# Scores with the low part of k over 64 rows, two query blocks side by side; the weight copy in three parts; some moves issued by ACT

**Profiler page.** One profiled execution on the slowest core, in us unless ns is written; L12 is line 12 of the kernel. 1 busy time (PEld: TensorE's weight loads), 2 busy tenths in 40 slices (PEclk: granted clock), 3 DMA queues, 4 the chain that ended last, 5 costly groups with the idle time before them and its releaser, 6 DMA issues.

```text
span 1830.7 us, 25223 instructions
## 1 busy us (share of the span) xinstructions
PE 1724.0 (94%) x8513; PEld 1368.8 (75%) x8513; DVE 1150.3 (63%) x2082; ACT 1236.4 (68%) x2494; POOL 696.3 (38%) x500
## 2 busy tenths in 40 slices
PE   5799999999999999999999959899999999999997
PEld 3567767777777777767777747688888888888886
DVE  6677887887887887887887758434242433334142
ACT  3688888888888888888888858434344443434342
POOL 2576666676676667666667640000000000000000
PEclk8899999999999999999999989999999999999999
DMA  5544454454464464454464460600000000000000
GB/s 163 139 113 115 125 137 114 124 138 114 125 144 108 124 148 109 123 145 108 118 150 108 116 163 21 253 12 1 24 23 1 23 1 24 0 24 14 10 12 13
DMA packets 72337, 161.37 MB, mean 88 GB/s; under 512 B 18576, under 2 KB 32144, under 8 KB 70544
## 3 DMA queue, kind: packets, MB, share of 16 engines
q1 hardware_dynamic: 72208, 159.74, 33.8%
HBM read 50.61 MB, written 19.92 MB: 39 GB/s over the span
## 4 chain that ended last, share of the span: by engine, by line
PE 61%; SPq 15%; DVE 6%; DMA 6%; ACT 5%; issue 4%; POOL 3%; ACTq 0%; DVEq 0%
PE bank L1203 32%; SPq L413 8%; SPq L416 7%; PE ps_t L632 5%; PE ps_s L619 5%; PE ps_v L645 4%; PE ps_m L591 3%; PE bank_y L1203 3%; PE ps_v L646 3%; DMA xn<-x 3%; POOL hl L402 3%; DVE pt_lo L865 2%; PE ps_m L578 2%; DMA k_st<-hl 2%; ACT pt_hi L738 2%
## 5 line engine op out<-in xcount | busy, mean ns | idle before, releaser
L865 DVE TENSOR_TENSOR pt_lo<-ps_t,pt_hi 128x512 fp32r<-128x512 f32 x512 | 344.0, 685 | 144.7 <-ACT pt_hi L738 141.4
L738 ACT ACTIVATE pt_hi<-ps_t 128x512 fp32r<-128x512 f32 x512 | 298.6, 599 | 91.0 <-PE ps_t L632 62.6
L729 ACT ACTIVATE ex<-ps_s,negmax 128x512 f32<-128x512 f32 x512 | 348.0, 691 | 8.7 <-DVE negmax L859 8.0
L632 PE MATMUL ps_t<-ident,ex 128*128 128x128 f32 x2048 | 312.2, 275 | 12.1 <-DVE pt_lo L865 9.1
L632 PEld LDWEIGHTS ps_t<-ident,ex 128*128 128x128 f32 x2048 | 248.5, 141 | 91.5 <-DVE pt_lo L865 25.9
L859 DVE TENSOR_REDUCE negmax<-ps_s 128x2 f32<-128x1024 f32 x256 | 311.1, 1215 | 2.0 <-PE ps_s L619 2.0
L619 PE MATMUL ps_s<-k_st,q_st 128*128 128x512 f32 x1024 | 299.6, 415 | 2.7 <-DMA k_st<-v_st 2.7
L1309 ACT ACTIVATE whole<-bank,sc 128x512 f32<-128x512 f32 x128 | 88.1, 688 | 281.7 <-PE bank L1203 281.7
L645 PE MATMUL ps_v<-pt_hi,v_st 128*128 128x512 f32 x512 | 244.3, 477 | 23.1 <-DVE pt_lo L865 21.7
L402 POOL TENSOR_TENSOR hl<-rm,hl 128x1024 fp32r<-128x1024 f32 x61 | 146.7, 2404 | 233.4 <-ACT hl L761 233.4
L1203 PE MATMUL bank<-act_b,w_r 128*128 128x512 f32 x1024 | 233.4, 389 | 0.0
(11 more groups left out here) (151 smaller groups left out, 2410.0 us busy)
## 6 DMA issues: line engine op xcount, KB each, us to landing
k_st<-hl SPq DMA_DIRECT2D x496, 128.0 KB, 2.4
q_st<-hl SPq DMA_DIRECT2D x496, 64.0 KB, 2.0
w_dram<-wf SPq DMA_DIRECT2D x8, 1408.0 KB, 6.6
xn<-wf SPq DMA_DIRECT2D x16, 512.0 KB, 3.7
w_r<-w_dram SPq DMA_DIRECT2D x2, 4096.0 KB, 16.0
xn<-x SPq DMA_DIRECT2D x8, 512.0 KB, 7.4
xr<-x SPq DMA_DIRECT2D x8, 512.0 KB, 4.1
x_dram<-xr SPq DMA_DIRECT2D x8, 512.0 KB, 3.2
```

The costliest lines, as they stand in the source:

```text
L632: ins = nc.tensor.transpose(ps_t[:, kt % 2, t * P:(t + 1) * P], ex[:, h % 2, t, kt * P:(kt + 1) * P], ident[:])
L729: nc.scalar.activation(ex[:, h % 2, t, :], ps_s[:, t, :], ACT.Exp, bias=negmax[:, h % 2, t:t + 1], accum_out=rsum[:, h, t:t + 1]).then_inc ...
L738: nc.scalar.activation(pt_hi[:, kt % 2, :], ps_t[:, kt % 2, :], ACT.Copy).then_inc(pt_hi_done, 1)
L865: nc.vector.tensor_tensor(pt_lo[:, kt % 2, :], ps_t[:, kt % 2, :], pt_hi[:, kt % 2, :].bitcast(F32), ALU.subtract).then_inc(pt_lo_done, 1)
```

**Starting point.**

| | before |
|---|---|
| time, median of 3 runs | 1833.92 us (1832.92 to 1834.81) |
| profiled execution: its own time | 1832.61 us |
| its span | 1830.7 us |
| PE busy | 1724.0 us (94%) |
| PE weight loads busy | 1368.8 us (75%) |
| ACT busy | 1236.4 us (68%) |
| DVE busy | 1150.3 us (63%) |
| POOL busy | 696.3 us (38%) |
| score products on PE (line 619) | 1024, 299.6 us busy |
| moves `k_st<-hl` and `q_st<-hl` | 496 each, 2.4 and 2.0 us from issue to landing |
| copy `w_dram<-wf` | 8, 1408 KB each |

**Reference program.**

```python
q = rope((c_q @ w_up_q.T).reshape(b, s, 16, 64).transpose(0, 2, 1, 3))
k = rope((c_kv @ w_up_k.T).reshape(b, s, 16, 64).transpose(0, 2, 1, 3))
scores = einsum('bhqd,bhkd->bhqk', q, k) / 8
out = einsum('bhqk,bhkd->bhqd', softmax(scores), v)
x = layernorm(x + out @ w_out.T + residual)      # residual = x
x = layernorm(x + network(x))                    # the second stage of the kernel
```

**Patch.** The product with the low part of k is made with the high part of q alone, over 64 rows, so that the low x low term is no longer computed. A pair is now the blocks `pair` and `pair + 2`; for blocks 2 and 3 the parts of q stand the other way round (high in partitions 64 to 127), so the two 64-row products of a pair use different partition halves and write different banks. To lay this out, `hl` holds q as high and low parts in alternating pieces of 256, and the q moves into partitions 0 to 63 take two pieces. The copy of the weights is issued in three parts between the groups of moves, and in the prologue ACT issues the second half (e = 1) of the moves of k.

```diff
--- before.py
+++ after.py
@@ -374,6 +374,15 @@
             units = NG // 2 * b + (g // 2 + 1)
             return 16 * QK_READS * units if g % 2 else 16 * QK_READS * units - 16 * QK_READS
 
+        def part(parts, w, i):
+
+            if w:
+                return parts[:, :, i, :]
+            return parts.rearrange("p e a s -> p e (a s)").rearrange("p e (u a x) -> p e u a x", u=2, a=2)[:, :, :, i, :]
+
+        def whole_of(rows, w):
+            return rows if w else rows.rearrange("p e (u x) -> p e u x", u=2)
+
         def multiply(eng, ops, b, w, e, g):
 
 
@@ -399,22 +408,29 @@
         def rope_los(eng, ops, b, w, g):
 
             eng.wait_ge(rope_hi, 2 * NG * b + (2 * g + w + 1))
-            ops.tensor_tensor(hl[:, :, 1, :], rm[:, 0:2, :], hl[:, :, 0, :].bitcast(F32),
-                                    ALU.subtract).then_inc(rope_lo, 1)
+            ops.tensor_tensor(part(hl[:], w, 1), whole_of(rm[:, 0:2, :], w), part(hl[:], w, 0).bitcast(F32),
+                              ALU.subtract).then_inc(rope_lo, 1)
+
+        def move_parts(eng, w, slot, parts, j, which, signal):
+
+            for e in which:
+                for half in range(2):
+                    r0 = 64 * half + 32 * e
+                    rows = parts[32 * j:32 * j + 32, e].rearrange("r a s -> r (a s)").bitcast(F32)
+                    if w == 0 and half == 0:
+                        outer = rows.rearrange("r (n x) -> r n x", n=4)[:, 0:4:3, :]
+                        eng.dma_start(q_st[r0:r0 + 32, slot, :].rearrange("r (n x) -> r n x", n=2).bitcast(F32),
+                                      outer).then_inc(signal, 16)
+                    elif w == 0:
+                        eng.dma_start(q_st[r0:r0 + 32, slot, :].bitcast(F32),
+                                      rows[:, S // 2:S // 2 + S]).then_inc(signal, 16)
+                    else:
+                        eng.dma_start(k_st[r0:r0 + 32, slot].rearrange("r a s -> r (a s)").bitcast(F32),
+                                      rows).then_inc(signal, 16)
 
         def attention_sync(sp):
             def move_head(w, slot, parts, j, signal):
-
-                for e in range(2):
-                    for half in range(2):
-                        r0 = 64 * half + 32 * e
-                        rows = parts[32 * j:32 * j + 32, e].rearrange("r a s -> r (a s)").bitcast(F32)
-                        if w == 0:
-                            sp.dma_start(q_st[r0:r0 + 32, slot, :].bitcast(F32),
-                                         rows[:, half * S:(half + 1) * S]).then_inc(signal, 16)
-                        else:
-                            sp.dma_start(k_st[r0:r0 + 32, slot].rearrange("r a s -> r (a s)").bitcast(F32),
-                                         rows).then_inc(signal, 16)
+                move_parts(sp, w, slot, parts, j, range(2), signal)
 
             def moves(b, w, g):
 
@@ -451,14 +467,18 @@
                 move_head(0, 0, hl, 0, head_placed[0])
                 move_head(0, 1, hl, 1, head_placed[1])
                 sp.wait_ge(rope_lo, 2)
-                move_head(1, 0, hl_0, 0, head_placed[0])
-                move_head(1, 1, hl_0, 1, head_placed[1])
+                for j in (0, 1):
+                    move_parts(sp, 1, j, hl_0, j, (0,), head_placed[j])
                 for j in (2, 3):
                     move_head(0, j, hl, j, head_placed[j])
-                    move_head(1, j, hl_0, j, head_placed[j])
+                    move_parts(sp, 1, j, hl_0, j, (0,), head_placed[j])
                 sp.wait_ge(rope_lo, 3)
                 for j in range(GH):
                     move_head(0, GH + j, hl_1, j, placed[0][1])
+
+            def copy_w(b, i):
+                first, past = 1024 * i, min(1024 * i + 1024, WF_COLS // NB)
+                sp.dma_start(w_copy_v[b][:, first:past], wf_v[b][:, first:past]).then_inc(w_copied, 16)
 
             def load_w(parts):
                 for i in parts:
@@ -493,14 +513,16 @@
                 sp.dma_start(s3_sb[:], s3).then_inc(sc_loaded, 16)
 
             def body(b, first=False, last=False):
-                sp.dma_start(w_copy_v[b], wf_v[b]).then_inc(w_copied, 16)
                 if not first and not last:
 
                     sp.wait_ge(chunk_seen, LOOKS * b + 1)
                     load_xn(b + 1)
                 moves(b, 1, 1)
+                copy_w(b, 0)
                 moves(b, 0, 2)
+                copy_w(b, 1)
                 moves(b, 1, 2)
+                copy_w(b, 2)
                 moves(b, 0, 3)
                 if not first:
                     store_x1(b - 1)
@@ -523,7 +545,7 @@
 
             def load_weights():
 
-                sp.wait_ge(w_copied, 16 * NB)
+                sp.wait_ge(w_copied, 3 * 16 * NB)
 
                 sp.wait_ge(s_ready, 2 * H * NB)
                 load_w((0, 1, 2))
@@ -613,11 +635,13 @@
                     pe.wait_ge(exp_done, TT * H * b + TT * (h - 1) + 2 * pair + 2)
                 elif not (isinstance(b, int) and b == 0):
                     pe.wait_ge(exp_done, TT * H * b + (2 * pair - 2))
-                for i in range(2):
-                    t = 2 * pair + i
-                    for part in range(2):
-                        ins = nc.tensor.matmul(ps_s[:, t, :], q_st[:, slot, t * P:(t + 1) * P], k_st[:, slot, part, :],
-                                               start=part == 0, stop=part == 1)
+                for i, t in enumerate((pair, pair + 2)):
+                    nc.tensor.matmul(ps_s[:, 2 * pair + i, :], q_st[:, slot, t * P:(t + 1) * P], k_st[:, slot, 0, :],
+                                     start=True, stop=False)
+                for i, t in enumerate((pair, pair + 2)):
+                    r = 64 * i
+                    ins = nc.tensor.matmul(ps_s[:, 2 * pair + i, :], q_st[r:r + 64, slot, t * P:(t + 1) * P],
+                                           k_st[r:r + 64, slot, 1, :], start=False, stop=True)
                 ins.then_inc(s_ready, 1)
 
             def transposes(b, h, kt):
@@ -725,8 +749,9 @@
             def exps(b, h, pair):
 
                 act.wait_ge(max_done, 2 * H * b + (2 * h + pair + 1))
-                for t in (2 * pair, 2 * pair + 1):
-                    nc.scalar.activation(ex[:, h % 2, t, :], ps_s[:, t, :], ACT.Exp, bias=negmax[:, h % 2, t:t + 1],
+                for i, t in enumerate((pair, pair + 2)):
+                    n = 2 * pair + i
+                    nc.scalar.activation(ex[:, h % 2, t, :], ps_s[:, n, :], ACT.Exp, bias=negmax[:, h % 2, n:n + 1],
                                          accum_out=rsum[:, h, t:t + 1]).then_inc(exp_done, 1)
 
             def pt_his(b, h, kt):
@@ -758,7 +783,7 @@
                     act.wait_ge(placed[1][(g - 1) % 2], placed_by(b, g - 1))
                 elif not isinstance(b, int) or b > 0:
                     act.wait_ge(placed[1][1], 16 * QK_READS * (NG // 2 * b))
-                nc.scalar.activation(hl[:, :, 0, :], rm[:, 0:2, :], ACT.Copy).then_inc(rope_hi, 1)
+                nc.scalar.activation(part(hl[:], w, 0), whole_of(rm[:, 0:2, :], w), ACT.Copy).then_inc(rope_hi, 1)
 
             def misc(b, key):
                 what = key[0]
@@ -791,7 +816,7 @@
                     act.wait_ge(ready["c"], i + 1)
                     nc.scalar.activation(c_hi[:, i, :], ps_s[:, 2 + i, :], ACT.Copy).then_inc(c_hi_done, 1)
                 act.wait_ge(rope_add, 1)
-                nc.scalar.activation(hl[:, :, 0, :], rm[:, 0:2, :], ACT.Copy).then_inc(rope_hi, 1)
+                nc.scalar.activation(part(hl[:], 0, 0), whole_of(rm[:, 0:2, :], 0), ACT.Copy).then_inc(rope_hi, 1)
                 for t in range(TT):
                     if t == 2:
                         act.wait_ge(rope_add, 2)
@@ -801,8 +826,10 @@
                                          ACT.Copy).then_inc(v_hi_done, 1)
 
                 act.wait_ge(rope_lo, 2)
+                for j in range(GH):
+                    move_parts(nc.scalar, 1, j, hl_0, j, (1,), head_placed[j])
                 act.wait_ge(rope_add, 3)
-                nc.scalar.activation(hl_1[:, :, 0, :].bitcast(F32R), rm_1[:, 0], ACT.Copy).then_inc(rope_hi, 1)
+                nc.scalar.activation(part(hl_1, 0, 0).bitcast(F32R), whole_of(rm_1[:, 0], 0), ACT.Copy).then_inc(rope_hi, 1)
                 for e, ps in enumerate((ps_v, ps_m)):
                     act.wait_ge(ready["qk"], nth(0, ("qk", 1, e, 1)))
                     nc.scalar.activation(rq[:, e, :], ps[:], ACT.Copy).then_inc(done["qk"], 1)
@@ -982,7 +1009,7 @@
                 maxes(0, 0, 0)
                 maxes(0, 0, 1)
                 dve.wait_ge(rope_hi, 3)
-                nc.vector.tensor_tensor(hl_1[:, :, 1, :].bitcast(F32R), rm_1[:, 0], hl_1[:, :, 0, :],
+                nc.vector.tensor_tensor(part(hl_1, 0, 1).bitcast(F32R), whole_of(rm_1[:, 0], 0), part(hl_1, 0, 0),
                                         ALU.subtract).then_inc(rope_lo, 1)
 
             def body(b, first=False, last=False):
```

**Forecast.** The prediction took PE to bound attention, with ACT close behind. From 1834 us it took 33 us, 30 from the score products and 3 at the start, giving 1801 us, range 1772 to 1842.

**Outcome.** New time over old: 1.0049, so close to no change.

The changed kernel takes 1843.76 us (median of 5 runs, 1840.46 to 1846.37) against 1833.92 us (5 runs, 1832.42 to 1837.65): a ratio of 1.0049, 95% interval 1.0031 to 1.0067. It is slower by about 10 us.

A forecast was written before the change was run, and what follows sets the result against it.

The forecast's parts named there:

- PE sets the pace, ACT close behind: Attention, roughly the first 1,200 us: in a sequence of 143 us PE is busy 138, ACT 123, DVE 116.
- The halves run at once and save 0.23 us a pair: Score products on PE: two 64-row products in opposite row halves overlap, so one product's time goes, 0.23 us a pair.
- Going in and out of the shape costs 0.08 us a pair: Score products on PE: both shape changes together cost about 0.08 us, leaving 0.15 us saved a pair, 38 us over 256.
- A fifth of the gain goes into waits for pt_lo: PE's waits on ACT and DVE in attention: a fifth of the 38 us turns into waits, leaving 30 us.
- The q moves in two pieces cost no issue more: Moves of q in two pieces of 1 KB: no added issue cost.
- The start gains 3 us: First 75 us: eight of 48 prologue issues go through ACT, about 6 us; half taken, with the copy behind first key moves.
- The strongest way to slower: PE drains before and after the 64-row products, losing 0.11 us a pair, about 1859 us; slower in all had chance 0.22.

The follow-up runs named there:

- The kernel without the side parts: The changed kernel with the copy in one piece and all moves issued by SP again, 64-row products kept: 1856.66 us (4 runs), ratio 1.0119.

**Why the prediction was wrong.**

The main cause of the outcome: the 64-row shape costs PE more at its borders than the overlap gives back. With the low products put back over all 128 rows, and all else of the change kept, the kernel took 1830.5 us instead of 1843.8. Two more terms of 10 and 13 us, of which the forecast had one at zero and one at 3 us, nearly cancel. In one table (medians in us; before 1833.9):

| | low products over 128 rows | over 64 rows, side by side |
|---|---|---|
| copy in one piece, moves on SP | 1844.0 | 1856.7 |
| copy in three parts, some moves on ACT | 1830.5 | 1843.8 |

Before + layout 10 + shape 13 - side parts 13 = 1844.

- *PE sets the pace, ACT close behind.* Right in the main: with the pair of halves issued twice, PE was busy for 62 us more and the kernel took 50 us more (one run). But PE was not alone: the new layout of q added under 3 us to PE's busy time (1724.0 to 1726.6 us) and still cost 10 us, with SP's issues on 15% of the chain before and 20% then.
- *The halves run at once and save 0.23 us a pair.* Right: they start 0.003 us apart in the median, a second pair of halves adds 0.24 us to the slot of a pair (medians 1.07 and 1.30 us), and leaving one of the two out does not shorten it (1.06 us).
- *Going in and out of the shape costs 0.08 us a pair.* This is the step that failed. Scores and transposes of a pair took 1.37 us (medians over all pairs that transposes follow); without one product that would be 1.14; they take 1.48. The borders cost 0.34 us, more than four times the forecast: 0.09 on the way in (two full products last 0.64 instead of 0.55), 0.20 on the way out (the halves hold PE for 0.43 instead of 0.23), and 0.06 in the transposes behind. So a pair lost 0.11 us, where the forecast had it save 0.15. The forecast took its price from a step between transposes and value products, where the shape of the array stays. A change of the rows in use is another kind of step: weight loads, which otherwise run ahead, stood idle for 0.36 and 0.25 us at these two borders.
- *A fifth of the gain goes into waits for pt_lo, the low part that DVE makes of the transposed exponentials.* The direction was right, and it works for a loss too, but the share was larger: about 31 us of added PE time, summed over the pairs, became 13 us of kernel time. Beside the kernel with the low products over 128 rows PE was busy for 23.7 us more and idle for 12.8 us less; of its waits, those of the transposes for pt_lo fell from 14.2 to 4.6 us over five and a half sequences.
- *The q moves in two pieces cost no issue more.* Wrong. Their number stayed, but each two-piece issue takes longer on SP (0.67 us to the next issue instead of 0.63), 0.41 us a group of sixteen, and SP's queue was on the chain. The layout with its moves, alone, made the kernel 10 us slower; the other pairing of blocks alone changed nothing (1834.4 us). That the longer issues carry these 10 us is argued, not isolated: from the chain, from their sum of 12.7 us, and from ACT's waits for q moves, which rose from 4.5 to 10.4 us with the layout and stayed at 5.1 us with the pairing. At the start, where half of the 10 us falls, a lower granted clock may add to it (0.90 against 0.95 over 60 to 130 us).
- *The start gains 3 us.* The mechanism was right, the size not, and the later part was overlooked: the copy in three parts and ACT's moves bring 13 us together, about 11 of them from the copy. With both taken back the first store of a sequence's result came 7.9 us later (267.0 instead of 259.1 us); that much is the start. There the copy no longer delays the key moves for which ACT, and behind ACT PE, waits. The rest comes in the sequences behind: the load of the next sequence's input, which was issued right behind the copy and stood on the chain with 7.3 to 8.6 us, lands in 4.0 us instead of 7.4.
- *The strongest way to slower: PE must empty itself before and after, 0.34 us against 0.23, 1859 us.* In PE's time this is what happened, with 0.34 us a pair that transposes follow, but that the digits agree is partly luck: it is not two equal drains of 0.17 us but 0.09, 0.20 and 0.06 us. The kernel without the side parts, at 1856.7 us, is near the 1859 us by luck as well: of that distance 13 us are the shape, not the 28 of 256 x 0.11, and 10 us are the layout. It should have had the larger chance: the length of one product against its pitch, 0.40 against 0.23 us, was in the rows before the change, and the step of 0.09 us that gave the price instead keeps the rows as they are. The Trainium skill states the rule in "TensorEngine Tiling (Array Packing)", section "Key Properties": changing the tiling mode, not just the tile, drains TensorE. The trace agrees in that PE loses time at both borders; whether the 0.34 us are all drain or partly weight loads that can't run ahead, these runs do not separate.

**What to carry to other kernels.**

Row tiling pays by the run, not by the product: price the borders of the shape, here 0.34 us in and out, against what the products between two borders save, here 0.23 us for two of 512 columns. With four halves in a row instead of two the same borders would be paid once for 0.46 us saved; that is an estimate from the slots above, and no run here had such an order in place of full products. And before a change that touches several things is judged, its parts should be taken back one at a time: this one held a gain of 13 us, about 11 of it from moving a bulk copy behind the transfers that are waited for, which the rest of it spent.

**What the runs showed of the hardware.**

- One 64-row product of 512 columns between full-array work holds PE for 0.42 us at the full clock, from its start to the next one behind, and two in opposite row halves for 0.43 us; a further pair adds 0.24 us (medians over 254 pairs).
- SP needs 0.67 us to issue a move of 32 rows in two pieces of 1 KB and 0.63 to 0.64 us in one of 2 KB, though both land in 2.0 us.
- Where PE waited longer at the start, the granted clock there was mostly lower: over 60 to 130 us the mean granted clock was 0.90 with the layout alone (longest wait of the transposes for pt_lo 7.9 us), 0.95 before (6.4 us) and 1.00 after the change (1.3 us). Full is 2.4 GHz, the lower level 1.2 GHz. It is no strict order: with the pairing alone it was 0.93 at a longest wait of 4.7 us. How much of the 10 and 13 us went that way was not measured.
